# Row maxima of a body's first pair per half of the queries, with 8 maximum matmuls ahead of the first scores instead of 24

## Chip, cores and metric

The kernel runs on one core of a Trainium2 chip. The metric is the device time of one execution in microseconds. The engines are TensorE (PE in the profile, its weight loads PEld), VectorE (DVE), ScalarE (ACT), GpSimd (POOL) and SyncE (SP), which issues most transfers. Each engine works through its own instruction list in order; semaphores tie the lists together.

## What is computed

The reference takes x (8 batches of 1024 rows by 128) and an adjacency matrix per batch, and adds four layers one after the other, each on a residual:

```
x = x + gnn0(adj, layernorm(x))     # max over up to 25 neighbours, then a linear layer, relu
x = x + ffn0(layernorm(x))          # one of 32 experts per row, chosen by argmax
x = x + gnn1(layernorm(x), adj)     # attention over the adjacency's relations
x = x + ffn1(layernorm(x))          # causal attention, 4 heads x 4 experts, then a mixture
# in ffn1, per batch, for 4 experts e x 4 heads n:
scores = einsum(q, k) * d ** 0.5 + causal
att = softmax(scores)
qkv = einsum(att, v)
```

The change concerns the softmax of the last layer. For each expert and head, a causal 1024 by 1024 score matrix needs the maximum of each of its rows before its exponentials can be taken.

## The kernel before

**Bodies.** The batches go through a software pipeline. One `body` carries, at the same time, the last layer's attention of one batch (called maps), the first three layers of the next one (first) and the neighbour search of the one after (search). After an opening and a body without attention, eight bodies have an attention; the first seven of them also have a first part, and six of them a search. The eighth has the attention alone (and the mixing of the batch before). Between bodies all engines meet at barriers.

**Slots.** Inside a body every engine walks through the same numbered slots. The attention's jobs are placed in slots by `maps_jobs`: 12 slots of projections, a head of 24 slots with one maximum matmul each, then 8 pairs (two heads of one expert) of `STEPS` = 24 slots with one score chunk each, and a drain of 14. The units of the other two parts are listed by `first_units` and `search_units` with estimated weights, and `lay` spreads them evenly over the slots: a projection slot has room 2.0, a slot of the head or of a pair 1.0, a slot of the drain 0.5. All these are orders only: an engine moves on to the next slot as soon as its own list allows.

**Maxima.** A pair's row maxima are 24 jobs: for each of its two heads g, for each of 8 query tiles i of 128 rows, one matmul of the queries with the first 512 keys (c = 0) and, for the tiles 4 to 7, one with the keys of the second half (c = 1). `MAXES` lists (i, c). Where the tile's own keys lie in that half, the matmul is as wide as the causal rows need (128, 256, 384 or 512 columns) and VectorE reduces it with a mask (L1520); elsewhere it has 512 columns and a plain reduction (L1524). After a head's last job VectorE folds its halves, negates the maxima and splits them into two parts in `mz` (L1528, L1532, L1534), and raises `mz_ready`. The results of the maximum matmuls go through a ring of three PSUM buffers, `ring_m`, which other jobs share.

**Folds.** A fold job (p, g, c) is TensorE's: it waits for `mz_ready`, transposes the negated maxima of 4 query tiles (L974), and ScalarE copies them into spare rows of the queries (L1133), so that the score matmul (L1006) subtracts the maximum by itself. The folds for the queries' first half come in a pair's first slot, those for the second half in slot `STEPS_0` - 2 = 6. A score chunk has one block of 128 keys and up to 512 queries; the first 8 chunks of a pair cover the first half of the queries. ScalarE takes the exponential (L1156), and the weighted sums (L1022) follow.

**Orders around the change.** The next pair's 24 maxima run in the first 20 slots (`MAX_STEPS`) of a pair, 1.2 to a slot; those of the first pair fill the head. On TensorE a slot's order is folds, score, other maps jobs, weighted sums, units. On VectorE it is first those maps jobs whose ring buffer is needed again in the same slot (`soon`), then mixing, then units, then the other maps jobs. In the drain stand the last transposes (gT), the gate's matmuls (L987), which VectorE adds up at L1541, and the last of the first part's normalisation units, ("ln", 2, 0) to ("ln", 2, 15); unit 15 of a normalisation writes `xn` in eight operations (L1295). The units that stand in the head of a middle body are the first normalisation (units 1 to 15), the transposes x1T (L858), the router's matmuls (L887) and its choice, and some of the search; from the first pair on come the experts' hidden-layer units "h" (L900, L901) and "y".

Of the kernel before, what the change touches and what calls it, by code (L numbers as in the profile page):

```python
# [11 lines left out]
ALU = mybir.AluOpType  # L12
# [5 lines left out]
T = N // P  # L18
# [21 lines left out]
HT = T // 2  # L40
# [7 lines left out]
          for c in range(2) for j in range(HT * (c + 1))]  # L48
# [2 lines left out]
ALL = PAIRS * STEPS  # L51

MAXES = [(i, c) for i in range(T) for c in range(i // HT + 1)]

# [1 line left out]

PROJECTIONS = [("x3T", 0), ("x3T", 1), ("sxT", 0), ("sxT", 1), ("k", 0), ("k", 1), ("q", 0, 0), ("q", 0, 1),
               ("v", 0), ("v", 1), ("sxN", 0), ("sxN", 1)]  # L60
HEAD = len(PROJECTIONS) + STEPS
DRAIN = LAG + 12
SLOTS_ALL = HEAD + ALL + DRAIN
MAX_STEPS = 20
# [14 lines left out]
def maps_jobs(slot):  # L79

    if slot < len(PROJECTIONS):
        return [PROJECTIONS[slot]]
    k = slot - HEAD
    if k < 0:
        return [("max", 0, k + STEPS)]
    p, s = divmod(k, STEPS)
    jobs = []
    if p < PAIRS and s == 0:
        jobs += [("fold", p, g, 0) for g in range(2)]
    if p < PAIRS and s == STEPS_0 - 2:  # L90
        jobs += [("fold", p, g, 1) for g in range(2)]
    if p + 1 < PAIRS:

        jobs += [("max", p + 1, m) for m in range(*(min(STEPS, -(-STEPS * n // MAX_STEPS)) for n in (s, s + 1)))]
    for c in range(2):
        q, r = divmod(k - OT_AT[c], STEPS)
        if r == 0 and 0 <= q < PAIRS:
            jobs.append(("oT", q, c))
    for e in range(NE):
        if slot == MASK_AT(e) + 3:  # L100
            jobs += [("gT", e, c) for c in range(2)]
        if slot == MASK_AT(e) + 5:
            jobs.append(("gate", e))
    if s == Q_AT and p % 2 == 0 and p // 2 + 1 < NE:
        jobs += [("q", p // 2 + 1, c) for c in range(2)]
    return jobs
# [211 lines left out]
def build(nc, a, out):  # L318


    with ExitStack() as ctx:
# [350 lines left out]
        def body(maps, first, search, mixing, opening=False):  # L672
            with nc.Block() as block:
# [167 lines left out]
                def _(pe):  # L841
# [91 lines left out]
                    def maps_job(name):  # L933
                        kind = name[0]
                        if kind == "x3T":
                            transposes(open_maps(name), lambda t: xn[:, t, :], half_tiles(name[1])).then_inc(m_ready, 1)
                        elif kind in ("sxT", "k", "q"):
                            c = name[-1]
                            w, src = {"sxT": (w_hl[:, :], x3T), "k": (wk[:, :], sT), "q": (wq[:, name[1] % NE, :], sT)}[kind]
                            dst = open_maps(name)  # L940
                            maps_taken(pe, ("x3T", c) if kind == "sxT" else ("sxT", c))
                            nc.tensor.matmul(dst[:, :], w, src[:, bank(c)], start=True, stop=True).then_inc(m_ready, 1)
                        elif kind == "v":
                            dst = open_maps(name)
                            for k, t in enumerate(half_tiles(name[1])):
                                last = nc.tensor.matmul(dst[:, cols(k)], sT[:, cols(t)], wv[:, :], start=True, stop=True)
                            last.then_inc(m_ready, 1)
                        elif kind == "sxN":
                            dst = open_maps(name)
                            nc.tensor.matmul(dst[:, :], ones_b[:, :], b_hl_row[:, :], start=True, stop=False)  # L950
                            for k, t in enumerate(half_tiles(name[1])):
                                last = nc.tensor.matmul(dst[:, cols(k)], x3T[:, cols(t)], w_hl[:, :], start=False, stop=k == HT - 1)
                            last.then_inc(m_ready, 1)
                        elif kind == "max":

                            _, p, m = name
                            e, n = p // 2, 2 * (p % 2) + m // len(MAXES)
                            i, c = MAXES[m % len(MAXES)]
                            if m == 0 and p % 2 == 0:
                                if p == 0:  # L960
                                    pe.wait_ge(stacked[0], 16 * 12)
                                pe.wait_ge(stacked[1 + e % 2], 16 * 12 * (e // 2 + 1))
                            dst = open_maps(name)
                            own = c == i // HT
                            w = (i % HT + 1) * P if own else HALF_N
                            nc.tensor.matmul(dst[:, 0:w], qs[e % 2][0:96, n, cols(i)], ks[0:96, n, c * HALF_N:c * HALF_N + w],  # L966
                                             start=True, stop=True).then_inc(m_ready, 1)
                        elif kind == "fold":

                            _, p, g, c = name  # L970
                            pe.wait_ge(mz_ready, 2 * p + g + 1)
                            dst = open_maps(name)
                            for k, t in enumerate(half_tiles(c)):
                                last = nc.tensor.matmul(dst[96:P, cols(k)], mz[:, g, t, :], identb[:, :], start=True, stop=True)  # L974
                            last.then_inc(m_ready, 1)
                        elif kind == "gT":
                            _, e, c = name
                            dst = open_maps(name)
                            pe.wait_ge(masked, e + 1)
                            transposes(dst, lambda t: outs[:, t, e, :, :].rearrange("p n d -> p (n d)"), half_tiles(c)).then_inc(m_ready, 1)  # L980
                        elif kind == "gate":

                            e = name[1]
                            dst = open_maps(name)
                            maps_taken(pe, ("gT", e, 1))
                            for t in range(T):
                                last = nc.tensor.matmul(dst[:, t * NH * NE:(t + 1) * NH * NE], gT[:, cols(t)], w_gate[:, e, :], start=True, stop=True)  # L987
                            last.then_inc(m_ready, 1)
                        elif kind == "oT":
                            _, p, c = name  # L990
                            dst = open_maps(name)
                            pe.wait_ge(o_out, 2 * p + c + 1)
                            transposes(dst, lambda k: osb[:, c, cols(k)], range(HT)).then_inc(m_ready, 1)
# [187 lines left out]
                def _(dve):  # L1181
# [316 lines left out]
                    def maps_job(name):  # L1498
# [13 lines left out]
                            nc.vector.tensor_copy(sxf[:, bank(name[1])], src[:, :]).then_inc(m_vec, 1)  # L1512
                        elif kind == "max":
                            _, p, m = name
                            g = m // len(MAXES)
                            i, c = MAXES[m % len(MAXES)]
                            if c == i // HT:

                                w = (i % HT + 1) * P
# [2 lines left out]
                                                               accum_out=mrow[:, g, i, c:c + 1]).then_inc(m_vec, 1)  # L1522
                            else:
                                nc.vector.tensor_reduce(mrow[:, g, i, c:c + 1], src[:, :], AX.X, ALU.max).then_inc(m_vec, 1)  # L1524
                            if m % len(MAXES) == len(MAXES) - 1:

                                maps_taken(dve, name)
                                did_m(nc.vector.tensor_tensor(mrow[:, g, HT:T, 0], mrow[:, g, HT:T, 0], mrow[:, g, HT:T, 1], ALU.max))  # L1528
# [446 lines left out]
```

## Time and profile before

| | |
|---|---|
| median of 3 runs | 3999.62 us (3984.62 to 4007.04) |
| the profiled execution | 3989.55 us, its span 3987.9 us |
| first maximum matmul to first score, fourth body | 1767.3 to 1797.5 us |
| mean granted clock of TensorE | 0.856 |

Times in the profile are microseconds from the start of the span. A row of a stretch gives its length and the busy time of each engine in it. PEclk is TensorE's granted clock as a share of its full 2.4 GHz: 0.50 is 1.2 GHz. A row of a group gives its busy time, the mean of one instruction in ns, and the idle time of the engine just before it, with what ended most of it. In the order of time, the brackets hold the idle time before an instruction and its releaser; "issue" is time in which the engine waited for nothing that the profile shows.

### The profile page before, as it was taken

To read this page: it belongs to the slowest core of one execution; us is meant where nothing else is said; L and a number is where in the kernel's file an instruction comes from. 1 tells how busy PE (TensorE), PEld (TensorE's weight loads), DVE (VectorE), ACT (ScalarE), POOL (GpSimd) and SP (SyncE) were. 2 spreads that over 40 slices of the span, in tenths; PEclk is the share of its full clock that TensorE was granted. 3 is DMA by queue.
4 is the path that set the end of the run, shared out by engine and by line. 5 is a ranking of instruction groups with operands and counts; after the bars stand their busy time and mean duration, and the time that the engine had idled before them with its cause. 6 is when DMAs were issued, how large, how long until landed. Compare 5 with 4: busy or idle time off the path is not lost. (4 is left out here: it accounts for less than half of the span.)

```text
span 3987.9 us, 46980 instructions
## 1 busy us (share of the span) xinstructions
PE 2905.5 (73%) x14469; PEld 1744.2 (44%) x14488; DVE 2499.9 (63%) x7269; ACT 1506.0 (38%) x2960; POOL 1008.7 (25%) x868
## 2 busy tenths in 40 slices
PE   0055588877887688868887788768887898798334
PEld 0033435454455345544554445434554455454223
DVE  6546657756675747765775667574775365554688
ACT  0413234542454235523453245423452355255111
POOL 5434231213212411223111322240221000100455
PEclk9977789988998688979998889869897999799556
DMA  5544333224321513133222333150412020200220
GB/s 117 85 64 91 86 48 71 51 45 86 67 54 18 107 21 96 26 88 49 69 49 63 69 67 56 29 103 12 98 27 59 16 69 12 64 17 16 53 63 21
DMA packets 176536, 229.51 MB, mean 58 GB/s; under 512 B 41084, under 2 KB 132778, under 8 KB 176234
## 3 DMA queue, kind: packets, MB, share of 16 engines
q1 hardware_dynamic: 140256, 173.10, 15.7%
q0 software_dynamic: 23168, 47.49, 12.5%
q10 hardware_dynamic: 12810, 5.38, 0.5%
q8 instruction: 129, 2.11, 0.2%
q14 instruction: 173, 1.42, 0.1%
HBM read 137.76 MB, written 25.17 MB: 41 GB/s over the span
## 5 line engine op out<-in xcount | busy, mean ns | idle before, releaser
L1156 ACT ACTIVATE probs<-pc 128x512 f32<-128x512 f32 (+3 forms) x1536 | 736.3, 492 | 1237.9 <-PE acc L1022 621.6
L799 POOL DMA_INDIRECT feats<-table,idx x684 | 675.4, 987 | 1667.7 <-DVE agg L1463 1200.7
L1520 DVE CUSTOM_DVE_ANT_0 ring_m<-ring_m,mask_max 128x128 f32<-128x128 f32 (+3 forms) x1024 | 498.7, 498 | 555.2 <-PE ring_m L966 541.3
L1006 PE MATMUL pc<-qs,ks 128*128 128x512 f32 (+3 forms) x1536 | 685.5, 454 | 108.9 <-ACT qs L1133 80.8
L966 PE MATMUL ring_m<-ks,qs 96*128 96x512 f32 (+3 forms) x1536 | 630.1, 443 | 140.4 <-issue 62.1
L1022 PE MATMUL acc<-probs,values 128*64 128x512 f32 (+3 forms) x3072 | 623.8, 530 | 0.0
L1524 DVE TENSOR_REDUCE mrow<-ring_m 128x1 f32<-128x512 f32 x512 | 351.0, 686 | 258.2 <-PE ring_m L966 244.4
L1006 PEld LDWEIGHTS pc<-qs,ks 128*128 128x128 f32 x1536 | 304.9, 199 | 355.9 <-ACT probs L1156 173.1
L966 PEld LDWEIGHTS ring_m<-ks,qs 96*128 96x128 f32 x1536 | 329.3, 221 | 225.0 <-DVE mrow L1520 91.5
L832 POOL TENSOR_TENSOR outs<-outs,pad 128x1024 f32<-128x1024 f32 x32 | 68.1, 2129 | 998.4 <-DVE outs L1555 998.2
L1022 PEld LDWEIGHTS acc<-probs,values 128*64 128x64 f32 x3072 | 197.7, 144 | 275.4 <-issue 229.4
L1008 PE MATMUL pc<-mask_exp,identb 128*128 128x128 bf16 x1024 | 238.3, 235 | 0.0
L858 PE MATMUL ring_f<-ident,xn 128*128 128x128 f32 x192 | 40.3, 360 | 265.9 <-DMA xn<-table 219.1
L900 PE MATMUL ring_f<-xT,w 128*128 128x512 f32 x256 | 166.8, 738 | 85.8 <-ACT scratch L1107 83.1
L1133 ACT ACTIVATE qs<-ring_m 32x512 fp32r<-32x512 f32 x256 | 138.2, 582 | 230.7 <-PE ring_m L974 229.1
L1175 ACT ACTIVATE adj<-adj,minus_half 128x1024 f32<-128x1024 int32 x64 | 73.4, 1147 | 263.7 <-DVE pri L1401 263.7
L1463 DVE TENSOR_REDUCE agg<-feats 128x128 f32<-128x1024 f32 (+1 forms) x60 | 136.1, 2268 | 43.3 <-DMA feats<-table,idx 37.5
L1008 PEld LDWEIGHTS pc<-mask_exp,identb 128*128 128x128 bf16 x1024 | 101.1, 99 | 131.0 <-issue 96.5
L1407 DVE MAX8 top<-pri 128x8 f32<-128x1024 f16 x128 | 156.3, 1221 | 0.9
L858 PEld LDWEIGHTS ring_f<-ident,xn 128*128 128x128 f32 x192 | 31.3, 186 | 284.0 <-DMA xn<-table 224.0
L910 PE MATMUL ring_f<-w,scratch 128*128 128x128 f32 x1024 | 134.7, 287 | 20.4 <-ACT scratch L1107 20.4
L930 PE MATMUL ring_f<-xn,scratch 128*128 128x128 f32 x1024 | 142.4, 298 | 9.4 <-ACT scratch L1112 8.5
(282 smaller groups left out, 4543.5 us busy)
## 6 DMA issues: line engine op xcount, KB each, us to landing
adj<-in_adj SPq DMA_DIRECT2D x128, 512.0 KB, 4.8
qs<-parts_h SPq DMA_DIRECT2D x192, 128.0 KB
qs<-probs SPq DMA_DIRECT2D x96, 128.0 KB
qs<-parts_l SPq DMA_DIRECT2D x96, 128.0 KB
feats<-table,idx POOLq DMA_INDIRECT x684, 5.2
x_d<-x SPq DMA_DIRECT2D x16, 512.0 KB, 3.9
ks<-parts_h SPq DMA_DIRECT2D x64, 128.0 KB, 2.5
x<-in_x SPq DMA_DIRECT2D x9, 512.0 KB, 5.0
```

Of the source, the lines that this page charges most:

```text
L799: nc.gpsimd.indirect_dma_start((feats_odd if odd else feats)[h][:, slot - h * HALF[0], :], None, table[0:TROWS, :] if opening else table[: ...
L900: nc.tensor.matmul(dst[:, :], w1[:, cols(c)], xT[:, bank(half)], start=True, stop=False)
L930: last = nc.tensor.matmul(dst[:, 0:P], pTs[i % 2][:, j, :], xn[:, j, :], start=(j == 0), stop=(j == T - 1))
L966: nc.tensor.matmul(dst[:, 0:w], qs[e % 2][0:96, n, cols(i)], ks[0:96, n, c * HALF_N:c * HALF_N + w], start=True, stop=True).then_inc(m_rea ...
L1006: last = nc.tensor.matmul(pc[k % 2][:, 0:w], ks[:, n, cols(j)], qs[p // 2 % 2][:, n, s0:s0 + w], start=True, stop=not own)
L1008: last = nc.tensor.matmul(pc[k % 2][:, 0:P], identb[:, :], mask_exp[:, :], start=False, stop=True)
L1022: nc.tensor.matmul(acc[64 * g:64 * g + 64, s0 - c * HALF_N:s0 - c * HALF_N + w], v, probs[k % PROBS][:, 0:w], start=(j == 0), stop=(j == H ...
L1133: nc.scalar.activation(qs[p // 2 % 2][96:P, 2 * (p % 2) + g, bank(c)], src[96:P, :], ACT.Copy).then_inc(m_act, 1)
L1156: nc.scalar.activation(probs[k % PROBS][:, 0:w], pc[k % 2][:, 0:w], ACT.Exp, scale=SCALE).then_inc(pr_ready, 1)
L1407: did_s(nc.vector.max(top[:, t, 8 * r:8 * r + 8], pri[r % 2][:, :]))
L1520: nc.vector.tensor_tensor_reduce(out=src[:, 0:w], in0=src[:, 0:w], in1=mask_max[:, HALF_N - w:], scale=1.0, scalar=-3.4e38, op0=ALU.add, o ...
L1524: nc.vector.tensor_reduce(mrow[:, g, i, c:c + 1], src[:, :], AX.X, ALU.max).then_inc(m_vec, 1)
```

## The change

Only for the first pair of a body (p = 0), the 24 maxima get another order, `FIRST_PAIR`: first the 8 of both heads whose queries and keys lie in the first half, all masked ones of 128 to 512 columns, then the 16 for the second half of the queries. The head of the body keeps `EARLY` = 8 slots for the first 8. The other 16 are placed in slots 0 to 4 of the first pair, four, three, three, three and three, beside that pair's scores. The folding on VectorE is done per half of the queries for both heads at once, after the 8th and after the 24th job, and a fold job of the first pair waits for its half. The second pair's maxima begin in slot 4 of the first pair and end in slot 23, instead of 0 to 19. `HEAD` falls from 36 to 20 slots, and with it the slots of a body from 242 to 226; the units of the other two parts are laid out anew over these. ("ln", 2, 15), the last unit of a body's first part, comes in the slot after the gate's job instead of in the same slot, where units stand before it.

```diff
@@ maxima and head
+FIRST_PAIR = [(g, i, 0) for g in range(2) for i in range(HT)] + [(g, i, c) for g in range(2) for i in range(HT, T) for c in range(2)]
+EARLY, CATCH_UP = 2 * HT, 5
+
+def max_block(p, m):
+
+    return FIRST_PAIR[m] if p == 0 else (m // len(MAXES), *MAXES[m % len(MAXES)])
...
-HEAD = len(PROJECTIONS) + STEPS
+HEAD = len(PROJECTIONS) + EARLY
@@ maps_jobs
     if k < 0:
-        return [("max", 0, k + STEPS)]
+        return [("max", 0, k + EARLY)]
...
+    if p == 0 and s < CATCH_UP:
+
+        jobs += [("max", 0, m) for m in range(*(EARLY + -(-(STEPS - EARLY) * n // CATCH_UP) for n in (s, s + 1)))]
     if p + 1 < PAIRS:
 
-        jobs += [("max", p + 1, m) for m in range(*(min(STEPS, -(-STEPS * n // MAX_STEPS)) for n in (s, s + 1)))]
+        begun = s - (STEPS - MAX_STEPS) if p == 0 else s
+        jobs += [("max", p + 1, m) for m in range(*(max(0, min(STEPS, -(-STEPS * n // MAX_STEPS))) for n in (begun, begun + 1)))]
@@ TensorE, max and fold
-                            e, n = p // 2, 2 * (p % 2) + m // len(MAXES)
-                            i, c = MAXES[m % len(MAXES)]
+                            g, i, c = max_block(p, m)
+                            e, n = p // 2, 2 * (p % 2) + g
...
-                            pe.wait_ge(mz_ready, 2 * p + g + 1)
+                            pe.wait_ge(mz_ready, 2 * p + (g if p else c) + 1)
@@ VectorE, max
-                            g = m // len(MAXES)
-                            i, c = MAXES[m % len(MAXES)]
+                            g, i, c = max_block(p, m)
...
-                            if m % len(MAXES) == len(MAXES) - 1:
+                            if p == 0 and m in (EARLY - 1, STEPS - 1):
+
+                                maps_taken(dve, name)
+                                mine = slice(HT * c, HT * (c + 1))
+                                if c:
+                                    did_m(nc.vector.tensor_tensor(mrow[:, :, mine, 0], mrow[:, :, mine, 0], mrow[:, :, mine, 1], ALU.max))
+                                    turn_m()
+                                did_m(nc.vector.tensor_scalar(mz[:, :, mine, 0], mrow[:, :, mine, 0], -1.0, None, ALU.mult))
+                                turn_m()
+                                nc.vector.scalar_tensor_tensor(mz[:, :, mine, 1], mrow[:, :, mine, 0], -1.0, mz[:, :, mine, 0],
+                                                               ALU.mult, ALU.subtract).then_inc(mz_ready, 1)
+                            if p and m % len(MAXES) == len(MAXES) - 1:
```

## Rows read from the trace of the kernel before

**Rows 1.** The page: the span, and busy us of each engine (share) xinstructions.
```profile
span 3987.9 us, 46980 instructions
...
PE 2905.5 (73%) x14469; PEld 1744.2 (44%) x14488; DVE 2499.9 (63%) x7269; ACT 1506.0 (38%) x2960; POOL 1008.7 (25%) x868
```

**Rows 2.** Stretches: PE, PEld, DVE, ACT, POOL busy (xinstructions), PEclk, DMA share, GB/s.
```profile
1767.30:1797.50 30.20, 20.24 (x65) 12.83 (x65) 26.67 (x123) 3.62 (x6) 19.51 (x20) 0.50 0.40 66
1797.50:1852.90 55.40, 47.33 (x224) 25.43 (x225) 28.18 (x66) 21.70 (x43) 17.20 (x18) 0.95 0.41 70
...
3447.30:3462.80 15.50, 12.94 (x32) 7.33 (x32) 13.35 (x46) 1.18 (x2) 0.00 (x0) 0.50 0.07 21
```

**Rows 3.** Groups by line, whole span, VectorE: busy, mean ns | idle before, releasers.
```profile
L1520 DVE CUSTOM_DVE_ANT_0 ring_m<-ring_m,mask_max 128x128 f32<-128x128 f32 (+3 forms) x1024 | 498.7, 498 | 555.2 <-PE ring_m L966 541.3 <-issue 12.1
L1524 DVE TENSOR_REDUCE mrow<-ring_m 128x1 f32<-128x512 f32 x512 | 351.0, 686 | 258.2 <-PE ring_m L966 244.4 <-issue 11.5
...
L1520 DVE DVE_READ_ACCUMULATOR2_ANT mrow<- 128x1 f32 x1024 | 144.4, 141 | 0.0
...
L1407 DVE MAX8 top<-pri 128x8 f32<-128x1024 f16 x128 | 156.3, 1221 | 0.9
```

**Rows 4.** Groups by form, TensorE, head of the fourth body.
```profile
L966 PE MATMUL ring_m<-ks,qs 96*128 96x512 f32 x12 | 8.8, 765 | 3.2 <-DVE mrow L1520 3.1
L887 PE MATMUL ring_f<-w_route,xT 128*128 128x32 f32 x16 | 3.5, 392 | 0.0
...
L858 PE MATMUL ring_f<-ident,xn 128*128 128x128 f32 x8 | 2.2, 427 | 3.3 <-DVE xn L1295 3.3
...
L893 PE MATMUL ring_f<-identb,onehot 128*32 128x128 bf16 x8 | 1.0, 308 | 0.6 <-DVE onehot L1338 0.6
```

**Rows 5.** Order of time, end of the head: start us, us, engine, line, [idle before].
```profile
1776.72 2.18 DVE L1295 TENSOR_SCALAR xn<-x,mv,ry 128x128 f32<-128x128 f32 x8
...
1794.80 0.68 DVE L1520 CUSTOM_DVE_ANT_0 ring_m<-ring_m,mask_max 128x512 f32<-128x512 f32 x1
...
1795.99 0.20 DVE L1534 SCALAR_TENSOR_TENSOR mz<-mrow,mz 128x8 bf16<-128x8 f32 x1
...
1797.53 0.79 PE L1006 MATMUL pc<-qs,ks 128*128 128x512 f32 x1 [0.68 <-ACT qs L1133]
```

**Rows 6.** Order of time, TensorE, first pair of the fourth body.
```profile
1800.19 0.78 PE L966 MATMUL ring_m<-ks,qs 96*128 96x512 f32 x1
1800.76 1.91 PE L900 MATMUL ring_f<-xT,w 128*128 128x512 f32 x2
...
1812.19 1.12 PE L900 MATMUL ring_f<-xT,w 128*128 128x512 f32 x2 [1.00 <-ACT scratch L1107]
...
1813.56 0.50 PE L1006 MATMUL pc<-qs,ks 128*128 128x512 f32 x1
1813.90 0.40 PE L966 MATMUL ring_m<-ks,qs 96*128 96x512 f32 x1
1814.14 2.04 PE L942 MATMUL ring_m<-sT,wq 128*128 128x512 f32 x4
```

**Rows 7.** Stretches after the first score, in three bodies; columns as in rows 2.
```profile
1797.50:1805.20 7.70, 7.67 (x22) 3.73 (x22) 4.77 (x15) 3.33 (x7) 4.74 (x6) 0.66 0.86 40
1362.60:1372.40 9.80, 9.79 (x22) 4.45 (x22) 6.16 (x15) 3.34 (x7) 4.74 (x6) 0.50 0.86 42
1372.40:1376.10 3.70, 3.70 (x11) 1.63 (x12) 1.91 (x6) 0.22 (x1) 2.26 (x3) 0.51 0.15 27
3462.80:3467.60 4.80, 4.80 (x17) 3.15 (x17) 2.53 (x9) 2.18 (x4) 0.00 (x0) 0.50 0.00 0
```

**Rows 8.** Order of time, drain of the fourth body and next start.
```profile
2148.52 2.14 DVE L1295 TENSOR_SCALAR xn<-x,mv,ry 128x128 f32<-128x128 f32 x8
...
2154.32 0.29 DVE L1541 TENSOR_TENSOR gl<-ring_m,gl 128x128 f32<-128x128 f32 x1 [3.67 <-PE ring_m L987]
2157.56 0.42 SPq L696 DMA_DIRECT2D x_d<-x  x1
```

## Prediction, made before the change was run

> **What bounds the kernel now.** The page's busy shares come first: TensorE is busy for 73% of the span and VectorE for 63%, so no engine fills it, and the stages have to be taken one by one [rows 1]. The table of stretches does that for one batch. The reader is to compare two lines of it. In the head, the 30.2 us in which the 24 maximum matmuls of the first pair run, VectorE is busy for 26.67 us and TensorE for 20.24, at a granted clock of 0.50; in the pair that follows TensorE is busy for 47.33 of 55.4 us, at 0.95, and VectorE for 28.18 only [rows 2]. So VectorE sets the pace of the head and TensorE that of the pairs. The view of the head by instruction agrees: before its 512-column maximum matmuls TensorE sat idle for 3.2 us, mostly until VectorE had read an earlier one [rows 4]. Last comes the order of time, for the two places where a wait can appear or go: the end of the head [rows 5] and the end of a body [rows 8].
>
> The change takes 16 maxima from a stage that VectorE bounds at half clock and puts them into one that TensorE bounds. No arithmetic is removed but one small VectorE operation. What can be won is idle time and half-clock time of TensorE, so I follow one middle body, and count 7 bodies that have a layer-one stage beside the attention, and the last one, which has none.
>
> **A, the head gets shorter.** Before, the first score matmul starts 30.2 us after the first maximum. After, the head has 8 slots: eight masked maxima, 8 x (0.498 + 0.141) = 5.1 us of VectorE [rows 3], and in the re-laid slots nearly the units that ran before as far as the normalisation's last step, which ended at 1776.72 + 2.18 = 1778.9, 11.6 us after the start [rows 5]. Up to there the old head had three unmasked and six masked maxima; the new one has eight masked: 3 x 0.686 less, 2 x 0.7 more, and one normalisation step of 0.6 us has moved ahead of the head. The two folding operations add 0.4, so the folded maxima are ready at about 10.9. From the last folding operation to the first score it took 1.5 us (1795.99 to 1797.53) [rows 5], but with one fold left; now both folds are due together, which I put at 2.1. First score at 13.0: **-17.2 us**. If all units stayed in the way it would be 18, if none, 8.
>
> **B, slots 0 to 4 get longer.** They took 7.7 us in this body [rows 7]. They get 16 maxima (6,656 columns, 13 times 512) and keep two of the next pair's six; the units in them are no longer two hidden-layer units but eight transposes (2.2 us in the head) and the router's matmuls (3.5) [rows 4]. A 512-column maximum took 0.57 us of TensorE at half clock (1800.19 to 1800.76) and 0.24 at full clock (1813.90 to 1814.14) [rows 6]. Five scores cost about 2.7 us at half clock: slots 0 to 4 of the last body, all at 0.50 and without units, took 4.8 us, of which six maxima (1,920 columns) are 2.1 [rows 7]. At half clock this makes 7.4 + 0.4 + 2.7 + 2.2 + 3.5 = 16.2 us. VectorE's floor is 8 x 0.686 + 8 x 0.639 = 10.6 [rows 3], less the last maximum, plus two wide search operations of about 1.2 each, as the row of one kind shows [rows 3], and 0.4 of small ones, after 1.3 us in which it waits for the first of them, since TensorE issues it behind the score: 14 us. The two sides are near each other and in-order queues rarely overlap fully; if TensorE is granted full clock on the way VectorE decides. I take 16.5: **+8.8**, with 14 and 19 as the ends.
>
> **C, work carried past slot 4.** At that point the new order is behind by four maxima of the next pair (1,536 columns, 0.9 us at full clock), the one-hot matmuls (1.0 at half clock [rows 4], 0.5 at full), and two hidden-layer units, one of which takes 1.37 us from issue to the next score (1812.19 to 1813.56) [rows 6]: **+4.2**. VectorE's share of it lies under TensorE, which in this pair is the longer by 19 us [rows 2].
>
> **Clock credit.** In this body the clock rose inside slots 0 to 4 (0.66 on average). In the third body, and two like it, it stayed at 0.50 through 9.8 us of slots and in two of these for 3.7 us more, at a busy share of 1 [rows 7]. The new order is past its saturated start by then: 2.1 us for three bodies and 1.85 for two, over seven: **-1.4** a body.
>
> **D, the second pair's fold loses its slack.** Its maxima now end in the last slot instead of four slots earlier. From the last masked maximum's start to the end of the folding operations took 1795.99 + 0.20 - 1794.80 = 1.4 us [rows 5], and TensorE has nothing queued between that matmul and the fold: **+1.5**. Below nothing it cannot be; the old slack was four slots.
>
> **E, the end of a body.** With 16 slots fewer the layer-one units are laid out anew, and the last step of the last normalisation falls into the slot after the gate's job instead of the same slot ahead of it. In the drain that step ran from 2148.52 for 2.14 us, while TensorE still worked for the gate; VectorE's gate addition came at 2154.32, and then the body ended, the next one's first store following at 2157.56 [rows 8]. Placed behind it, 2.14 us come after the last work of the body, in all seven bodies: **+2.1**. By the Trainium skill (TensorE: Matmul & The Clock Gate, Architectural detail) VectorE is a strict FIFO, so it can't take the step forward while it waits for the gate. The wait in front of 2154.32 with nothing taken forward agrees; by that rule the 2.1 us are certain, and if it did not hold they would be nothing.
>
> **F, small waits in the shorter slots 5 to 14.** They lose the hidden-layer matmuls that covered the copy of the second fold (0.7 us of waiting for such a copy stand at the first score [rows 5]), and VectorE has more to do there: **+1.7**, between 0.3 and 4.
>
> **At nothing.** Five folding operations replace six. The transfers and gathers of the re-laid units keep their order in the queues of SP and GpSimd and only come a slot or two sooner against the attention; the double buffers that they fill cover that, and if one of them came late the maxima queued behind its reader on VectorE would wait as long. The body that has no attention loses only empty slots.
>
> The sum for a body: -17.2 + 8.8 + 4.2 - 1.4 + 1.5 + 2.1 + 1.7 = -0.3 us, seven times -2 us. The last body: its head of 15.5 us [rows 2] becomes 5.1 + 0.6 + 2.1 = 7.8 (-7.7); slots 0 to 4 grow from 4.8 to about 11.8 (+7.0; TensorE 7.4 + 2.7 + 0.4, VectorE 1.3 + 10); +0.9 carried, -1.6 of clock, +1.5 for D and +0.7 for F: +0.8. Together -1 us. The profiled execution took 3989.55 us, 10 below the median of the three runs, 3999.62. So I forecast **no change, 3999 us**, and for this case alone 3982 to 4018, which is 2.7 us a body either way, about the ends of B.
>
> **Rivals.**
> 1. *Slower: half clock goes on.* TensorE's clock stays at 0.50 past slot 4. For it: throughout the head it was 0.50 with TensorE busy for two thirds [rows 2], and slots that VectorE paces look the same. Against it: with 16.2 us of half-clock work TensorE is nearly unbroken there. At a busy share near 1 each microsecond so spent costs half of one; 10 us more a body make 5, 35 in all, 4034 us. It decides from 20 / 7 / 0.5 = 6 us more a body.
> 2. *Faster: the clock rises early.* The new head ends 17 us sooner and TensorE is saturated from there, so full clock comes inside slots 0 to 4, B falls to VectorE's 14 us (-2.5), F to 0.3 (-1.4) and D half vanishes (-0.8): -5.0 a body, 35 in all, 3964 us. For it: in the last body the clock was 0.50 for the 4.8 us of slots 0 to 4 and unbroken work came before each rise [rows 7]. Against it: VectorE then starves TensorE. The Trainium skill (TensorE: Matmul & The Clock Gate, What's actually happening) has activity releasing a clock that is throttled by default; that speaks for this rival, and the 0.51 of a stretch with a busy share of 1 [rows 7] shows that a release can be late.
> 3. *The head does not shrink as it should.* VectorE's other units fill it: at 18 us instead of 13 the gain is 5 us a body smaller, 4034 us. For it: VectorE is at 88% in the head [rows 2]. Against it: its units are counted in A.
>
> **How the numbers follow.** No change 0.52, rival 1 0.23, rival 2 0.19, rival 3 0.06. About 0.5% (20 us) is what a measurement tells from no change, so faster 0.19, same 0.52, slower 0.29. The range reaches into rivals 1 and 2, from 3964 to 4040 us, and leaves out half of rival 2 and somewhat less of rivals 1 and 3.
>
> **What would show it.** In the profile after: first score 12 to 14 us after the first maximum (A); sixth score some 16.5 us after the first (B); clock of the stretch between at 0.5 to 0.7; TensorE idle about 1.5 us ahead of the second pair's first fold (D); the normalisation's eight operations behind the gate's addition at each body's end (E). I am wrong if slots 0 to 4 take under 14 or over 19 us, if half clock lasts past slot 4, or if the re-laid units change waits in the later pairs, which I cost at nothing since TensorE's work there is only moved.

## The result: 3% slower, where no change was forecast

The changed kernel takes 4115.41 us (median of 4 runs, 4110.10 to 4125.52) against 3995.08 us for the kernel before on the same chip (median of 4): ratio 1.0303, 95% interval 1.0266 to 1.0341. The forecast was 3999 us, 3964 to 4040. It was wrong. Lines of the changed kernel stand 11 to 21 lower down than in the rows of before: a score is L1017, a hidden-layer matmul L911, a maximum matmul L977, a fold L985.

The page of its profiled execution (4113.29 us), span and busy time:

```profile
span 4111.6 us, 46997 instructions
...
PE 2987.4 (73%) x14488; PEld 1804.7 (44%) x14488; DVE 2475.7 (60%) x7261; ACT 1506.0 (37%) x2960; POOL 1018.4 (25%) x868
```

TensorE is busy 82 us longer than in [rows 1] for the same matmuls, and VectorE 24 us less. The mean granted clock went from 0.856 to 0.826. The stretches of the fourth body show where; they answer to [rows 2] and have its columns: the head, the eight pairs, the tail up to the next body.

```profile
1821.30:1834.90 13.60, 5.07 (x17) 3.02 (x17) 11.36 (x48) 2.31 (x4) 6.90 (x8) 0.50 0.35 106
1834.90:1898.40 63.50, 54.62 (x196) 27.29 (x196) 41.23 (x132) 20.42 (x41) 28.86 (x30) 0.77 0.47 66
1898.40:1962.00 63.60, 56.05 (x236) 30.63 (x236) 24.48 (x70) 19.89 (x39) 11.01 (x11) 0.80 0.12 18
1962.00:2021.90 59.90, 50.80 (x248) 33.30 (x248) 32.37 (x111) 19.74 (x39) 8.27 (x7) 0.76 0.33 69
...
2223.90:2243.70 19.80, 7.27 (x34) 6.62 (x35) 6.52 (x21) 1.20 (x2) 2.12 (x1) 0.57 0.18 46
```

In the kernel before, the second and third pair of this body were:

```profile
1852.90:1910.40 57.50, 48.85 (x232) 25.77 (x232) 25.19 (x71) 20.11 (x40) 12.09 (x12) 0.91 0.19 14
1910.40:1949.80 39.40, 35.11 (x176) 19.73 (x176) 33.97 (x113) 18.55 (x38) 9.90 (x9) 0.91 0.51 121
```

The head is 16.6 us shorter, the first three pairs together 34.7 us longer, at a clock of 0.76 to 0.80 instead of 0.91 to 0.95. Bodies differ, so this is the mean of the seven that have a layer-one stage beside the attention, in us, worked out from the start of each pair's first score (the projections ahead of the head, 34.6 and 33.8 us, are in the body and have no column):

| | head | pair 0 | pair 1 | pair 2 | pairs 3 to 7 | tail | body |
|---|---|---|---|---|---|---|---|
| before | 29.8 | 58.4 | 57.0 | 39.4 | 188.6 | 16.5 | 424.3 |
| after | 12.6 | 59.2 | 63.2 | 57.6 | 195.9 | 18.1 | 440.5 |

That is 16.1 us a body, 113 in all. The body without attention took 10.1 us more, the last one 0.8: 124 us, the difference of the two profiled executions.

**What happens at a pair's edge.** The layer-one units are laid out over all slots of a body by weight. With 16 slots fewer ahead of the pairs, those of the hidden layer moved against the pairs: in the kernel before, its two groups of eight stood in slots 2 to 13 of pairs 0 and 1, under the wide scores and the wait for a fold; now they stand from slot 14 or 15 of one pair to slot 0 or 1 of the next, among scores of 256 and 128 columns. In order of time, TensorE at the edge of pairs 0 and 1 (start us, us, line, operation, in brackets the wait before it and who ended it):

```profile
1889.18 1.12 PE L911 MATMUL ring_f<-xT,w 128*128 128x512 f32 x2 [0.46 <-ACT scratch L1118]
1890.24 0.38 PE L912 MATMUL ring_f<-adj,spread 32*128 32x512 bf16 x1
...
1891.90 1.97 PE L911 MATMUL ring_f<-xT,w 128*128 128x512 f32 x2 [0.66 <-ACT scratch L1118]
1893.81 0.60 PE L912 MATMUL ring_f<-adj,spread 32*128 32x512 bf16 x1
...
1896.98 0.61 PE L985 MATMUL ring_m<-identb,mz 128*32 128x128 bf16 x4 [0.96 <-DVE mz L1555]
1898.36 0.76 PE L1017 MATMUL pc<-qs,ks 128*128 128x512 f32 x1 [0.77 <-ACT qs L1144]
...
1900.52 2.08 PE L911 MATMUL ring_f<-xT,w 128*128 128x512 f32 x2 [0.73 <-ACT scratch L1118]
...
1907.27 2.08 PE L911 MATMUL ring_f<-xT,w 128*128 128x512 f32 x2 [1.38 <-ACT scratch L1118]
```

A wait for ScalarE's copy out of one of the two hidden-layer buffers comes ahead of each pair of hidden-layer matmuls, and the fold's two waits come on top. None is longer than 1.4 us, and such waits are not new: the kernel before has 5.7 us of them in pair 0 and 4.8 in pair 1, the longest 1.4 too, against 2.4 and 5.3 here. New is where they stand, among the narrow scores and the fold's waits. The same two matmuls take 1.12 us at 1889.18 and 1.97 at 1891.90, as the clock has halved. It stays there for 30.7 us and then comes back:

```profile
1892.00:1922.70 30.70, 25.57 (x76) 13.37 (x78) 9.91 (x28) 7.95 (x15) 0.00 (x0) 0.50 0.07 4
1922.70:1953.00 30.30, 28.39 (x146) 16.08 (x142) 15.97 (x48) 10.98 (x21) 3.83 (x5) 1.00 0.09 25
```

In the first of these stretches TensorE issues 76 matmuls, in the second, as long, 146. At the edge of pairs 1 and 2 the same happens, at 1960.3 for 20.5 us. The Trainium skill (TensorE: Matmul & The Clock Gate, A second HAM failure mode: psum-queue depth-cycling) tells of another kernel in which TensorE idles for moments between groups of matmuls so often that its clock swings between its two levels, and whose throughput falls by what each swing costs. This edge agrees, with waits of 0.46 to 1.38 us and 30.7 us at half clock.

At the edge of pairs 2 and 3 the clock falls too, at 2014.9 for 17.1 us, but there in the middle of one long wait. VectorE, and then TensorE:

```profile
2013.07 2.73 DVE L1474 TENSOR_REDUCE agg<-feats 128x128 f32<-128x1536 f32 x1
...
2015.90 2.14 DVE L1306 TENSOR_SCALAR xn<-x,mv,ry 128x128 f32<-128x128 f32 x8
```

```profile
2018.10 1.97 PE L869 MATMUL ring_f<-ident,xn 128*128 128x128 f32 x8 [5.67 <-DVE xn L1306]
```

These are the transposes of the second normalisation. In the kernel before they stand in slot 14 of pair 2, two slots behind the normalisation's last step, and TensorE does not wait for them in any body. Now they stand in slot 23, again two slots behind, but at the narrow end of the pair, and VectorE, with a reduction of 2.73 us ahead of that step, is late. (That the place is the reason is read from the order; no run isolates it.) TensorE waits 5.7 us in four bodies, 5.0 in two and 1.5 in one, 34 us in all. The wait is in e2, e3, e5 and e13 below, which have the new layout, up to 3.0 us of it in e8, which has one half way, and not in e1 and e4, which have the old one.

**The body without attention.** VectorE's queue at its end, in order of time, the last leaky step of the attention over edges being L1388:

```profile
422.44 0.15 DVE L1494 TENSOR_REDUCE beyond<-others 128x1 f32<-128x8 f32 x1
433.77 1.87 DVE L1474 TENSOR_REDUCE agg<-feats 128x128 f32<-128x1024 f32 x1 [11.18 <-DMA feats<-table,idx]
...
436.02 1.22 DVE L1388 SCALAR_TENSOR_TENSOR scratch<-scratch 128x1024 f32<-128x1024 f32 x1
```

The re-laying put this step behind a search unit's reduction, and so behind its gathers. In the kernel before it ran at 424.6, ahead of them, 11.5 us sooner; this body is 10.1 us longer. ScalarE had written its input by 415.3. The Trainium skill (TensorE: Matmul & The Clock Gate, Architectural detail) calls VectorE a strict FIFO; the step that was ready and not taken forward agrees.

### The profile page after: what moved, and what is told of

It is laid out like the page before. It is cut to its first block and busy times, and to the rows that moved or that the text cites. A ratio compares the mean times of both kernels' runs of the same rounds, so it can differ in the third digit from the quotient of the medians.

```text
span 4111.6 us, 46997 instructions
## 1 busy us (share of the span) xinstructions
PE 2987.4 (73%) x14488; PEld 1804.7 (44%) x14488; DVE 2475.7 (60%) x7261; ACT 1506.0 (37%) x2960; POOL 1018.4 (25%) x868
## 5 line engine op out<-in xcount | busy, mean ns | idle before, releaser
L1017 PE MATMUL pc<-qs,ks 128*128 128x512 f32 (+3 forms) x1536 | 711.9, 473 | 81.4 <-ACT qs L1144 62.9
L977 PE MATMUL ring_m<-ks,qs 96*128 96x512 f32 (+3 forms) x1536 | 629.7, 445 | 144.1 <-issue 63.4
L1033 PE MATMUL acc<-probs,values 128*64 128x512 f32 (+3 forms) x3072 | 633.9, 537 | 0.0
L1017 PEld LDWEIGHTS pc<-qs,ks 128*128 128x128 f32 x1536 | 315.2, 207 | 336.7 <-ACT probs L1167 168.3
L977 PEld LDWEIGHTS ring_m<-ks,qs 96*128 96x128 f32 x1536 | 334.9, 226 | 229.0 <-DVE mrow L1530 91.9
L1019 PE MATMUL pc<-mask_exp,identb 128*128 128x128 bf16 x1024 | 249.6, 246 | 0.0
L911 PE MATMUL ring_f<-xT,w 128*128 128x512 f32 x256 | 171.0, 755 | 72.3 <-ACT scratch L1118 69.7
L869 PE MATMUL ring_f<-ident,scratch 128*128 128x128 f32 x512 | 91.1, 325 | 116.9 <-ACT scratch L1106 116.8
L921 PE MATMUL ring_f<-w,scratch 128*128 128x128 f32 x1024 | 154.9, 315 | 16.4 <-ACT scratch L1118 16.4
L869 PEld LDWEIGHTS ring_f<-ident,xn 128*128 128x128 f32 x192 | 34.7, 203 | 296.2 <-DMA xn<-table 224.9
L930 PE MATMUL ring_f<-xT,aT 128*128 128x512 f32 x256 | 157.6, 708 | 5.7 <-DVE aT L1358 5.5
L921 PEld LDWEIGHTS ring_f<-w,scratch 128*128 128x128 f32 x1024 | 148.2, 227 | 26.7 <-ACT scratch L1118 23.6
```

The source lines that it names most:

```text
L869: last = nc.tensor.transpose(dst[:, cols(k)], src(t), ident[:, :])
L911: nc.tensor.matmul(dst[:, :], w1[:, cols(c)], xT[:, bank(half)], start=True, stop=False)
L921: nc.tensor.matmul(dst[:, cols(k)], hid[:, c, cols(k)], w2[:, c, :], start=(c == 0), stop=False)
L930: nc.tensor.matmul(dst[:, :], aT[:, cols(i)], xT[:, bank(c)], start=True, stop=True).then_inc(f_ready, 1)
L1017: last = nc.tensor.matmul(pc[k % 2][:, 0:w], ks[:, n, cols(j)], qs[p // 2 % 2][:, n, s0:s0 + w], start=True, stop=not own)
L1019: last = nc.tensor.matmul(pc[k % 2][:, 0:P], identb[:, :], mask_exp[:, :], start=False, stop=True)
```

## The experiments

All ratios are to the kernel before on the same chip, with 95% intervals; stage times are of the fourth body. The first four separate three theories: the new layout of the units costs (T1), the second pair's late fold (T2), VectorE's pace in slots 0 to 4 (T3).

**e1: the maxima moved, the old layout kept.**
```diff
-ROOM_PROJECTIONS, ROOM_MAXES, ROOM_DRAIN = 2.0, 1.0, 0.5
+ROOM_PROJECTIONS, ROOM_MAXES, ROOM_DRAIN = 2.0, 3.0, 0.5
```


> The change, but each of the head's 8 slots has room 3.0, so that the units of the other two parts stand against the pairs, the drain and the gate where they stood before. Theory 1 (the re-laid units are the cost: other waits in the second and third pair, half clock after them, the last normalisation step behind the gate): most of the 120 us goes, 3990 to 4025 us, the third pair back from 56-60 to about 40 us. Theory 2 (the second pair's late fold lets the clock fall, and half clock in the first three pairs follows): 4090 to 4120 us, half clock after the second pair's first fold as in the changed kernel. Theory 3 (VectorE paces slots 0 to 4, with 16 maxima at once): 4080 us or more, the first pair stays long.

Measured 1.0114 (1.0073 to 1.0154). Head 22.9 us, slots 0 to 4 18.7, pair 0 71.6, pair 2 39.3; the body without attention as before. Most of the loss is gone, as T1 has it, but 4035 us is above the range given for T1, and pair 0 is as long as T3 says.

**e2: the kernel before with the new layout alone.**
```diff
-ROOM_PROJECTIONS, ROOM_MAXES, ROOM_DRAIN = 2.0, 1.0, 0.5
+ROOM_PROJECTIONS, ROOM_MAXES, ROOM_DRAIN = 2.0, 1 / 3, 0.5
```


> The kernel before, with its 24 maxima in the head, but each of the head's slots has room 1/3, so that the units stand against the pairs, the drain and the gate where the changed kernel has them. Theory 1: 4080 us or more although no maximum has moved, the third pair at 55 us or more, some 10 us more in the body without attention. Theories 2 and 3: within 25 us of the kernel before (2 us at each body's end and 10 us in the body without attention are the layout's in any case).

Measured 1.0275 (1.0233 to 1.0318): nearly the whole loss, with no maximum moved. Its head, pair 0 and pair 1:

```profile
1828.40:1849.10 20.70, 13.51 (x32) 7.38 (x32) 19.86 (x74) 2.42 (x4) 11.35 (x11) 0.50 0.29 82
1849.10:1897.50 48.40, 40.26 (x179) 20.04 (x180) 31.14 (x103) 20.25 (x41) 24.63 (x26) 0.92 0.62 80
1897.50:1960.50 63.00, 55.23 (x235) 30.33 (x236) 24.47 (x70) 19.89 (x39) 10.84 (x11) 0.81 0.14 19
```

The head is 9.5 us shorter than in [rows 2] with all 24 maxima in it. So more than half of what the changed kernel saves in the head is not the maxima: it is units that went elsewhere.

**e3: the second pair's maxima in slots 4 to 19, so that its fold has its slack back.**
```diff
-        begun = s - (STEPS - MAX_STEPS) if p == 0 else s
+        begun, steps = (s - (STEPS - MAX_STEPS), 2 * MAX_STEPS - STEPS) if p == 0 else (s, MAX_STEPS)
...
```


> The change, but the second pair's maxima, begun in slot 4 as in the change, end in slot 19 (1.5 a slot), so that its first fold has its four slots of slack again. Theory 2: half clock no longer follows the second pair's first fold, 12 us a body less, 4030 us or less. Theory 1: 1 to 2 us a body less, 4095 to 4115 us, third pair as long as in the change.

Measured 1.0268 (1.0224 to 1.0312). T2 is worth about 0.35% (e1 and e4 differ by 0.37%), and in both cases the intervals overlap.

**e4: e1 and e3 together.**

> Both: room 3.0 for the head's slots and the second pair's maxima ended in slot 19. Theory 1: like the first of these runs, or up to 10 us faster, perhaps at or below the kernel before. Theory 2: at or below 4030 us, and well below the first run.

Measured 1.0077 (1.0053 to 1.0101), mean clock 0.858. What is left lies in the head and pair 0:

```profile
1775.90:1798.90 23.00, 10.61 (x50) 8.64 (x50) 16.79 (x81) 3.51 (x6) 15.00 (x16) 0.50 0.33 80
1798.90:1868.20 69.30, 58.82 (x240) 31.13 (x240) 37.86 (x98) 22.01 (x43) 20.05 (x22) 0.83 0.44 60
```

T1 holds; for the rest, moving the maxima gains 7.3 us in the head and loses 14 in pair 0 (7.2 and 9.9 as the mean of seven bodies).

**e5: does the layout cost by the half clock (theory W), or by its waits and the units' places (theory V)?** The changed kernel with 36 spare matmuls a body at the edges.
```diff
+                    def fill(n, fresh):
+                        for _ in range(n):
+                            nc.tensor.matmul(acc[0:64, :], mask_max[:, 0:64], mask_max[:, :], start=fresh, stop=fresh)
...
                             if 0 <= k < ALL:
+                                if k in (STEPS, 2 * STEPS, 3 * STEPS):
+                                    fill(4, False)
                                 scores(k)
...
                         for _, name in units(slot, "pe"):
+                            if maps is not None and STEPS_0 + LAG < k < 3 * STEPS and (k % STEPS >= 16 or k % STEPS < LAG - 1):
+                                if name[0] == "h" or name[0] == "y" and name[2] == 0:
+                                    fill(2, False)
                             first_unit(name)
```


> The changed kernel with spare matmuls on TensorE (512 columns of bfloat16, zero weights, added to the weighted sums' accumulator and so changing nothing) ahead of the 12 hidden-layer units that stand in slots 16 to 23 or slot 0 around the edges of pairs 0, 1 and 2 (two each) and ahead of the first score of pairs 1, 2 and 3 (four each): 36 a body, 7.7 us at full clock. Theory W (the short waits of TensorE around the pairs' edges let its clock fall, and the half clock that follows is the cost): the clock of pairs 0 to 2 rises from 0.77, 0.80, 0.76 to 0.85 or more, these pairs get 10 to 25 us a body shorter in spite of the added work, ratio to before 1.005 to 1.020. Theory V (the waits themselves and the units' place in the order are the cost, and the clock only a companion): clock about as it was, pairs 0 to 2 some 5 to 8 us a body longer, ratio 1.035 to 1.045.

Measured 1.0086 (1.0053 to 1.0120): work that computes nothing wins back 2.2 of the 3.0 points. The mean clock is 0.858 again. Pairs 0 to 2, and then the edge of pairs 0 and 1:

```profile
1806.90:1869.50 62.60, 56.07 (x210) 27.88 (x210) 41.22 (x132) 20.42 (x41) 28.17 (x30) 0.82 0.51 67
1869.50:1926.90 57.40, 52.79 (x253) 28.88 (x252) 24.31 (x70) 19.89 (x39) 10.98 (x12) 0.94 0.14 20
1926.90:1980.60 53.70, 44.92 (x253) 28.43 (x253) 32.25 (x111) 19.62 (x39) 7.66 (x7) 0.90 0.36 76
```

```profile
1868.18 0.40 PE L989 MATMUL ring_m<-identb,mz 128*32 128x128 bf16 x4 [1.17 <-DVE mz L1564]
1868.51 1.05 PE L874 MATMUL acc<-mask_max 128*64 128x512 bf16 x4
1869.49 0.50 PE L1021 MATMUL pc<-qs,ks 128*128 128x512 f32 x1
...
1871.33 1.12 PE L915 MATMUL ring_f<-xT,w 128*128 128x512 f32 x2 [0.43 <-ACT scratch L1127]
...
1875.89 1.13 PE L915 MATMUL ring_f<-xT,w 128*128 128x512 f32 x2 [1.59 <-ACT scratch L1127]
```

Waits are still there (1.17, 0.43 and 1.59 us), and the hidden-layer matmuls take 1.12 us, not 2.08. Behind the last of these waits the clock still falls, at 1877.8, but for 6.8 us in place of 30.7. Pairs 1 and 2 are 12.4 us shorter with the added work in them. As the mean of seven bodies, pairs 0 to 2 stand at half clock for 29.0 us in the kernel before, 70.2 in the changed one and 34.1 here, and take 154.8, 180.1 and 169.6 us.

Theory W holds for the greater part; the fast pair 0 that W named did not come (0.82, not 0.85). Theory V keeps a part: the wait for the normalised rows is here as in the changed kernel (5.68 us at 1976.34), 34 us over the seven bodies, which is as much as the ratio leaves (0.86% of 3998 us). Spare work and the body without attention are in that rest too, so the two sums being near proves nothing.

**e9: the control.** The kernel before with 32 of the same matmuls, ahead of its own hidden-layer units and the same first scores.
```diff
+                                if k in (STEPS, 2 * STEPS, 3 * STEPS):
+                                    fill(4, False)
...
                         for _, name in units(slot, "pe"):
+                            if maps is not None and 0 <= k < 2 * STEPS and name[0] == "h":
+                                if k % STEPS in (5, 7, 8, 13) or k in (2, 4):
+                                    fill(2, k < 5)
                             first_unit(name)
```


> Control for e5: the kernel before with the same spare matmuls, two ahead of each of 10 hidden-layer units (in slots 2, 4, 5, 7, 8 and 13 of pair 0 and 5, 7, 8 and 13 of pair 1, where the kernel before has them) and four ahead of the first score of pairs 1, 2 and 3: 32 a body, 6.9 us at full clock. If e5 won back what the new places of the units had lost (theory W), there is little half clock to win here, and the spare work costs some or all of itself: pairs 0 to 2 the same to 5 us a body longer, ratio 0.998 to 1.010. If spare matmuls help any order of these units alike, whatever its waits (rival), pairs 0 to 2 get over 5 us a body shorter and the ratio falls below 0.99.

Measured 1.0014 (0.9986 to 1.0043). The spare work is no remedy in itself: it repairs what the new layout broke. It acts here too, both ways: pair 1 went to full clock (53.9 us, 57.5 before), but pair 0 fell to 0.85 (62.8 us, 55.4 before).

**e8: half way between the layouts** (`ROOM_MAXES` 2.0 in the changed kernel).

> The changed kernel with only the room of a head slot set from 1 to 2, so that the layer-one units stand half way between the old layout (e1, 1.0114) and the new (1.030): the first eight hidden-layer units in slots 9 to 19 of pair 0, four of them in the narrow slots at the pair's end, and only output matmuls across the edge. Theory W and V both: the cost goes with the number of hidden-layer units that stand within some six slots ahead of an edge and behind it (12 in the changed kernel, 4 here, none in e1), so a ratio of 1.013 to 1.022. If instead any shift against the pairs costs, or the cost comes from elsewhere in the layout (the gathers, the normalisations), it is off that line: below 1.010 or above 1.026.

Measured 1.0194 (1.0156 to 1.0232), inside the range given. But the loss lies elsewhere: pair 1 at full clock in 53.9 us, pair 0 at 66.9, and pairs 6 and 7 at 45.6 and 42.5 us (37.5 and 39.4 in the changed kernel), so that the ratio was right by luck. The count of units at the edges is too simple a rule.

**e6, e7, e10, e12, e13: is the rest half clock too?** e6 is e4 with two spare matmuls ahead of each of the head's 8 maxima, e7 the kernel before with one ahead of each of 24. e10 adds to e6 spare matmuls in the waits at the head's end and one ahead of each late maximum; e12 has in place of these last 16 one group of eight, in the one wait of slot 1. e13 is e5 with e3's slack and spare matmuls through the waits of head and slot 3.
```diff
 # e6, e7: in the maximum job, in the head
+                            if head:
+                                fill(2, True)
                             dst = open_maps(name)
 # in e7: fill(1, True)
 # e12 against e10
-                                fill(2 if m < EARLY else 1, True)
+                                fill(2 if m < EARLY else 8 if m == EARLY + 4 else 0, True)
```


> The kernel of e4 (the maxima moved, the old layout of the units, the second pair's maxima over slots 4 to 19) with two spare 512-column matmuls on TensorE ahead of each of the 8 maximum matmuls of the head (16 a body, into the weighted sums' accumulator, which is started anew later). If what is left of e4's cost (1.0077) is that slots 0 to 4 and what follows begin at half clock, the clock rises in the head or in slots 0 to 4, first to sixth score falls from 18.7 us to about 14, pair 0 from 69 to under 60, ratio to before 0.985 to 1.000. If VectorE paces slots 0 to 4 and the half clock is only what TensorE shows while it waits for it, pair 0 stays at 67 to 70 and the ratio at 1.005 to 1.012.

> The kernel before, with one spare 512-column matmul ahead of each of the 24 maximum matmuls of the head (24 a body). A control for e6: if spare matmuls raise the clock, the head stays near 30 us, since VectorE paces it, and slots 0 to 4 fall from 7.7 us to about 5: 3 to 5 us a body, ratio 0.991 to 0.996. If the clock does not rise, or TensorE becomes the pace of the head, the head gets up to 5 us longer: ratio 1.000 to 1.010.

> The kernel of e6 with more spare matmuls in the places where its trace shows TensorE waiting at the end of the head: eight ahead of the transposes of the normalised rows and eight ahead of the one-hot matmuls (where the clock fell again after it had risen at 1799.5 us), two ahead of each first fold and four ahead of the first score, one ahead of each of the 16 maxima of slots 0 to 4. If half clock at the pair's start is what is left of the cost with the old layout (rival 1), the clock is near 1 when the first score starts, the time from first to sixth score falls from 18.8 us to about 14, where VectorE sets it, pair 0 from 70 to 55 to 62, ratio to before 0.985 to 1.002. If VectorE sets the pace of slots 0 to 4 already, these stay at 17 to 19 us and pair 0 at 65 to 70, ratio 1.003 to 1.012.

> The kernel of e10 without the 16 spare matmuls ahead of the maxima of slots 0 to 4; in their place one group of eight ahead of the fifth of these maxima, where e4, e6 and e10 all show TensorE waiting 1.8 to 2.7 us for VectorE and its clock falling right behind. If the spare work in slots 0 to 4 was what made e10 worse, and that one wait is what brings the half clock back: slots 0 to 4 fall to 14 to 16 us (18.7 in e4, 25.0 in e10), pair 0 to 56 to 63 (69.4 and 75.4), ratio 0.995 to 1.006. If bridging one wait is not enough and the clock falls at the next one, slots 0 to 4 stay at 17 us or more and pair 0 at 66 or more, ratio 1.006 to 1.014.

> The kernel of e5 (the changed kernel, new layout, spare matmuls at the pairs' edges) with the second pair's maxima over slots 4 to 19 as in e3, and spare matmuls through the waits of the head and of slot 3: two ahead of each of the head's 8 maxima, ten ahead of the first fold, two ahead of the second, four ahead of the first score and four ahead of the eleventh late maximum. If half clock is all that e5 still costs, pair 0 falls from 62.6 to about 52 to 56 and the ratio from 1.0086 to between 0.990 and 1.002. If the late work itself sets pair 0, it stays at 60 or more and the ratio at 1.003 to 1.012.

| | ratio | interval | head | slots 0 to 4 | pair 0 |
|---|---|---|---|---|---|
| e4 | 1.0077 | 1.0053 to 1.0101 | 22.9 | 18.7 | 69.4 |
| e6 | 1.0094 | 1.0063 to 1.0126 | 22.4 | 18.8 | 69.7 |
| e7 | 1.0142 | 1.0081 to 1.0202 | 37.4 | 7.3 | 59.1 |
| e10 | 1.0182 | 1.0112 to 1.0252 | 21.7 | 25.0 | 75.4 |
| e12 | 1.0073 | 1.0042 to 1.0104 | 21.7 | 18.3 | 68.8 |
| e13 | 1.0124 | 1.0048 to 1.0199 | 16.6 | 12.6 | 56.8 |

None beat the kernel before, and e7, e10 and e13 lie outside all the ranges given for them. In e6 the clock rose in the head, but fell again 3.5 us ahead of the first score, and slots 0 to 4 were at 0.50 as in e4. In e7 TensorE became the pace of the head (busy for 34.9 of 37.4 us, at 0.50 throughout), and the rise that I wanted did not come there. In e10 the clock did rise in the head, fell behind one wait of 1.81 us in slot 1, and then the spare work itself lay in the path at half clock. e12 is the one to read. Its head and pair 0:

```profile
1777.30:1799.00 21.70, 20.73 (x88) 9.50 (x87) 16.91 (x81) 3.51 (x6) 13.96 (x15) 0.79 0.26 66
1799.00:1867.90 68.90, 58.47 (x250) 30.67 (x249) 37.96 (x98) 22.01 (x43) 21.08 (x23) 0.90 0.44 61
```

The clock of pair 0 went from 0.83 to 0.90 and its time did not move, nor did the ratio. (The expectation names e4, e6 and e10 for the fall behind that wait; in e4 and e6 the clock of this body was at 0.50 ahead of it already.) In slots 0 to 4 VectorE waits 3.2 us for the first late maximum, and then 2.3 us ended by nothing that the profile shows; it is busy for 13.1 of 18.3 us and TensorE for 16.0, so neither fills the stage. That they wait for each other, as T3 has it, is likely and not shown. Half clock for 13.7 us is still in pair 0, so the two shares of the last 0.7% stay open. In e13 pair 0 fell to 56.8 us at 0.97 and the fourth body from 437.1 to 433.8, as half clock would have it. But as the mean of seven bodies the spare work takes from the head what pair 0 gains, 4.3 us (428.7 us a body in e5, 428.6 here), and it made the last body 8 us longer (579.0 against 570.6 in e5), and its ratio can't be told from e5's. With nothing gained by the body, e13 does not show that half clock is all that is left.

## Why the prediction was wrong

**A** held in its size: 13.5 us to the first score (13.0 forecast), and -17.2 us as the mean of seven bodies. **B** held in this body: slots 0 to 4 took 16.0 us (16.5 forecast), +8.3 on [rows 7]; over seven bodies the mean is +6.2 where I had +8.8. **D** was there, as the 0.96 us in front of the fold at 1896.98, and e3 puts it at about 0.35%, 2 us a body, where I had 1.5; its interval does not tell that from nothing. **E** was there: the normalisation's last step follows the gate's addition, and the next store comes at 2238.80, 4.7 us after the gate instead of 3.2 [rows 8]; +1.5 of tail, where I had +2.1.

```profile
2234.09 0.29 DVE L1562 TENSOR_TENSOR gl<-ring_m,gl 128x128 f32<-128x128 f32 x1 [5.64 <-PE ring_m L998]
2234.29 2.13 DVE L1306 TENSOR_SCALAR xn<-x,mv,ry 128x128 f32<-128x128 f32 x8
```

**The step that failed is "At nothing"**, with the sentence that the later pairs cost nothing "since TensorE's work there is only moved". I named changed waits there as a sign of being wrong, and gave them no price, no rival and no chance. Three things were wrong in it. It looked at transfers and gathers, which "only come a slot or two sooner against the attention"; the hidden layer's units come 12 or 13 slots later, onto the narrow slots and the edges. Moved work is free only if it runs at the same clock. And it can meet a wait that was not there: the 5.67 us for the normalised rows. For pairs 0 to 2 I had +14.8 us (B, C, F, D and the clock credit); the mean is +25.2: +0.8, +6.2 and +18.2. Part of the latter two is work that left pair 0. The excess is 10.4 a body. The new wait, 4.9 us a body, can be up to half of it. Half clock, which lasts 41 us a body longer in these pairs, is the greater cost: e5 gives back 10.5 there (180.1 to 169.6 us), with 7.7 us of spare work at full clock added and the wait still in. Pairs 3 to 7, at nothing in my sum, cost 7.3 us a body. In the fourth body e2 has them at 202.3 us as the changed kernel (202.0), e4 at 194.2 as the kernel before, so the layout does that too. Half clock grew there as well, from 18.0 to 30.0 us a body; by which waits, no run here tells. "The body that has no attention loses only empty slots" failed as well, by 10 us: its queues were re-ordered, and e1 with the old layout has them back.

**Rival 1** (half clock lasts past slot 4, 4034 us) was the nearest, by its mechanism and not by its place or size: I looked for it only in slots that VectorE paces. It is there (0.82 over the rest of pair 0), but most of the half clock is around the edges behind pairs 0, 1 and 2. The **clock credit** of -1.4 us counted a body's start alone. **Rival 2** did not come: 0.61 in slots 0 to 4. **Rival 3** did not come either.

There is also a slip in the accounting that A's success hides. The 17 us were not the maxima's alone: with the units kept in place (e1, e4) the head shrinks by 7.3 us, and by moving units alone (e2) by 9.5. A saving that comes from units leaving a stage is a debt in the stage where they land, and I booked it in pair 0 only: 5.7 us of transposes and router's matmuls in B, and C. What these pushed on from pair 0 I did not follow. Small slips in the sums change nothing: A's terms give 10.7 us for the folded maxima where I wrote 10.9, C's four maxima are 0.7 us by its row and not 0.9, and rival 2's terms add up to 4.7 us and not 5.0.

## What to carry to other kernels

When an edit changes the length of a stage that a planner fills, print where every other unit lands before and after, and look there for two things: a result that is now needed among shorter slots than before, and clusters of short waits, above all where small matmuls, a refilled buffer and a stage's first wait meet. Price such a cluster by the half clock that can follow it, not by its waits. And before a saving in one stage is booked, ask which part of it is work that has only gone to another.

## What the runs showed of the hardware

- TensorE's clock fell to 0.50, the lower of its two levels, after waits of 0.46 and 0.66 us, and with further waits of 0.73 to 1.38 us it stayed there for 30.7 us, in which TensorE was busy for 25.6. With spare matmuls between waits of 1.17, 0.43 and 1.59 us at the same place (e5) it was at 0.50 for 6.8 us. Thirty-six matmuls a body that compute nothing took 2.1% off the changed kernel's time (1.0086 over 1.0303).
- A busy TensorE does not always get its clock back: in e7 it was busy for 93% of a head of 37.4 us, all of it at 0.50, while in e12 the clock rose within a head of 21.7 us (0.79 on average). No run here says why.
